# Expert numbers in groups of eight and a reordered routing head in a fused attention and mixture-of-experts kernel

### What does this kernel compute?

```python
xn = layernorm(x)                                  # x: (2, 2048, 128)
xm = xn * time_mix + shift(xn) * (1 - time_mix)
k, v, r = exp(min(xm @ Wk.T, 60)), xm @ Wv.T, xm @ Wr.T
s = (sigmoid(r) * wkv(k * v) / (wkv(k) + 1e-16)) @ Wo.T   # wkv: decaying sum over time
e = argmax(xn @ Wg + bg)                           # one of 8 experts for each token
h = relu(xn @ W1[e] + b1[e])                       # 128 -> 512
g = silu(h @ W2[e] + b2[e])                        # 512 -> 128
out = x + s * g
```

### Which lines change?

Five things change. (1) The expert numbers are read from `etab` eight at a time into registers; TensorE and ScalarE read the next eight four slots ahead. (2) The one-hots are written in views whose last axis is a pair of half-precision elements, with the compared scalar stored twice; `iota_s` and `tokc` get half-precision copies, made by GpSimd. (3) The 32 inverse products run in three parts, each after its part of the one-hots; they come after 8 instead of 12 key, value and receptance products. (4) `b2` is added with one full-precision row of `b2` and a row of ones, where before GpSimd split the biases into three bfloat16 parts and a product over 96 rows added them. (5) Some instructions of the head stand in another order.

```diff
+class Experts:
+    def fetch(self):
+        n = len(self.of)
+        regs = [self.eng.alloc_register(f"{self.name}_{n + i}") for i in range(GROUP)]
+        self.eng.load(regs, self.etab[0:1, n:n + GROUP])
+        self.of += [self.eng.snap(r, donate=True, min_val=0, max_val=E - 1) for r in regs]
+
+    def fetch_for(self, n):
+        if n % GROUP == 0 and n < NS:
+            self.fetch()
...
-INV_AFTER = 3 * NBB
-EARLY = 3 * NBB + 1
+INV_AFTER = 2 * NBB
+EARLY = 3 * NBB
...
             for n in range(SLOTS):
-                e = sp.value_load(etab[0:1, n:n + 1], min_val=0, max_val=E - 1)
+                experts.fetch_for(n)
...
-            pool.wait_ge(ld_bias, 16 * 6)
-
-            step.link(g.tensor_copy(bias_part[:, 0, :, :], bias_nat[:, :, :]))
...
-            g.tensor_tensor(pick2[:, :, :], bias_rows[:, 1, :].unsqueeze(1).to_broadcast([BK, E, P]),
-                            same_row[0:BK, 0:E].unsqueeze(2).to_broadcast([BK, E, P]), ALU.mult
-                            ).then_inc(bias_ready, 1)
...
-            def rows_onehot(h):
-
-                t = slice(h * HN, (h + 1) * HN)
-                return v.tensor_tensor(ohlo[:, t, :], iota_q[:, :].unsqueeze(1).to_broadcast([P, HN, P]),
-                                       lo_h[:, t].unsqueeze(2).to_broadcast([P, HN, P]), ALU.is_equal)
+            pairs = lambda a: a.rearrange("p (j two) -> p j two", two=2).unsqueeze(1)
+            grid_of = lambda a: a.rearrange("p n (j two) -> p n j two", two=2)
+
+            def rows_onehot(n0, n1):
+
+                shape = [P, n1 - n0, P // 2, 2]
+                return v.tensor_tensor(grid_of(ohlo[:, n0:n1, :]), pairs(iota_q[:, :]).to_broadcast(shape),
+                                       lo_h[:, n0:n1, :].unsqueeze(2).to_broadcast(shape), ALU.is_equal)
...
-            v.tensor_tensor(ohhi[:, :, :], is_hi[:, :, :], tokc[:, :].unsqueeze(2).to_broadcast([P, NT, NS]), ALU.mult)
-            rows_onehot(1).then_inc(onehots, 1)
+            shape = [P, NT, NS // 2, 2]
+            step.link(v.tensor_tensor(grid_of(is_hi), pairs(iota_sh[:, :]).to_broadcast(shape),
+                                      hi_h[:, :, :].unsqueeze(2).to_broadcast(shape), ALU.is_equal))
+            v.tensor_tensor(grid_of(ohhi), grid_of(is_hi), tokc_h[:, :, :].unsqueeze(2).to_broadcast(shape),
+                            ALU.mult).then_inc(onehots, 1)
+            rows_onehot(HN, HN + HN // 2).then_inc(onehots, 1)
+            rows_onehot(HN + HN // 2, NT).then_inc(onehots, 1)
...
             copy_xnT(7)
+            mix_here(3)
+            copy_logits(1)
             act.wait_ge(wT_ps, 1)
             s.copy(wT[:, :, :].rearrange("p t d -> p (t d)"), psW[:, :]).then_inc(wT_ready, 1)
-            copy_logits(1)
...
-                e = act.value_load(etab[0:1, n:n + 1], min_val=0, max_val=E - 1)
...
+                experts.fetch_for(n + GROUP // 2)
...
+            for upto, tiles in enumerate((range(HN), range(HN, HN + HN // 2), range(HN + HN // 2, NT)), 1):
+                pe.wait_ge(onehots, upto)
+                for n in tiles:
+                    last = t.matmul(psG[:, 0:NS], ohlo[:, n, :], ohhi[:, n, :], start=(n == 0), stop=(n == NT - 1))
...
-                t.matmul(psYe[n % 2][:, 0:P], ones[0:BK, :],
-                         pick2[:, bass.ds(e, 1), :].rearrange("p o d -> p (o d)"), start=True, stop=False)
+                t.matmul(psYe[n % 2][:, 0:P], ones_row[:, :], b2_row[:, bass.ds(e * P, P)], start=True, stop=False)
...
-                if n + 1 < SLOTS:
-                    picked = expert(n + 1)
+                experts.fetch_for(n + GROUP // 2)
```

More of the change, by code:

```diff
@@ L30 @@
 NS = TURNS * RING
+GROUP = 8
 PROJECT_AFTER = 6
@@ L48 @@
 BQ = E * HC
-BK = 3 * BQ
 class Steps:
@@ L65, in link, with __init__ @@
         self.eng.wait_ge(self.sem, self.n)
+class Experts:
+    def __init__(self, eng, name, etab):
+        self.eng, self.name, self.etab, self.of = eng, name, etab, []
+    def fetch(self):
[6 more added lines that the diff above has]
+            self.fetch()
 def mixture_kernel(nc, x, time_decay, time_first, time_mix, Wk, Wv, Wr, Wo, Wg, bg, W1, b1, W2, b2, out):
@@ L102, in mixture_kernel @@
         lgT = sb("lgT", [P, BATCH, BLK])
[L103 to L106, removed]
+        b1_nat = sb("b1_nat", [BQ, P])
         b1T = sb("b1T", [P, BQ])
-        same_row = sb("same_row", [P, BQ], BF16)
-        pick2 = sb("pick2", [BK, E, P], BF16)
+        b2_row = sb("b2_row", [1, E * P])
+        ones_row = sb("ones_row", [1, P])
         tmix = sb("tmix", [P, 1])
@@ L149, in mixture_kernel @@
         hi_up = sb("hi_up", [P, NT])
-        lo_h = sb("lo_h", [P, NT], F16)
+        lo_h = sb("lo_h", [P, NT, 2], F16)
         tiles_up = sb("tiles_up", [P, E])
@@ L157, in mixture_kernel @@
         base_n = sb("base_n", [P, NT])
-        hi_h = sb("hi_h", [P, NT], F16)
+        hi_h = sb("hi_h", [P, NT, 2], F16)
         iota_s = sb("iota_s", [P, NS])
@@ L162, in mixture_kernel @@
         iota_q = sb("iota_q", [P, P], F16)
+        iota_sh = sb("iota_sh", [P, NS], F16)
         tokc = sb("tokc", [P, NT])
+        tokc_h = sb("tokc_h", [P, NT, 2], F16)
         ohlo = sb("ohlo", [P, NT, P], F16)
@@ L207, in mixture_kernel @@
         ld_bias = sem("ld_bias")
-        bias_clear = sem("bias_clear")
-        same_row_ready = sem("same_row_ready")
         ones_ready = sem("ones_ready")
@@ L214, in mixture_kernel @@
         act_step = sem("act_step")
-        bias_ready = sem("bias_ready")
         dec_ready = sem("dec_ready")
@@ L233, in mixture_kernel @@
         ld_bg = sem("ld_bg")
+        bgp_clear = sem("bgp_clear")
         logits_ps = sem("logits_ps")
@@ L268, in mixture_kernel @@
         stored = sem("stored")
-        NCONST = 14
+        NCONST = 15
         KVR = [(w, c) for b in range(BATCH) for w in range(3) for c in range(b * NBB, (b + 1) * NBB)]
@@ L278, in mixture_kernel @@
         g_v = g_rows[0:TOK, :].rearrange("(n p) d -> p n d", p=P)
-        HALF = NT // 2
+        HALF = HN = NT // 2
         block = ctx.enter_context(nc.Block())
@@ L289, in _ @@
                 sp.dma_start(wnat[:, t, :], w).then_inc(ld_proj, 16)
-            sp.wait_ge(bias_clear, 1)
+            sp.wait_ge(bgp_clear, 1)
             for j in range(TPB):
                 sp.dma_start(bgp[j * 32:j * 32 + E, :], bg.rearrange("(e o) -> e o", o=1)).then_inc(ld_bg, 16)
[L293 to L296, removed]
+            sp.dma_start(b1_nat[:, :], b1.rearrange("e (c h) -> (e c) h", h=P)).then_inc(ld_bias, 16)
+            sp.dma_start(b2_row[:, :], b2.rearrange("(o e) d -> o (e d)", o=1)).then_inc(ld_bias, 16)
             sp.wait_ge(ld_small, 16 * 2)
             sp.wait_ge(ld_proj, 16 * 4)
-            sp.wait_ge(ld_bias, 16 * 6)
+            sp.wait_ge(ld_bias, 16 * 2)
             sp.dma_start(w1[:, :, :], W1.rearrange("e d h -> d e h")).then_inc(ld_w1, 16)
@@ L311, in _ @@
             sp.wait_ge(ld_w1, 16)
+            experts = Experts(sp, "sp_expert", etab)
             for n in range(SLOTS):
-                e = sp.value_load(etab[0:1, n:n + 1], min_val=0, max_val=E - 1)
+                experts.fetch_for(n)
                 if n >= 2:
                     sp.wait_ge(hid_ps, n - 1)
-                sp.dma_start(w1e[n % 2][:, :], w1[:, bass.ds(e, 1), :].rearrange("p o h -> p (o h)")
+                sp.dma_start(w1e[n % 2][:, :], w1[:, bass.ds(experts.of[n], 1), :].rearrange("p o h -> p (o h)")
                              ).then_inc(w1e_in[n % 2], 16)
@@ L341, in _ @@
                             pattern=[[-1, P]], channel_multiplier=1).then_inc(consts, 1)
[L342 to L350, removed]
+            g.memset(bgp[:, :], 0.0).then_inc(bgp_clear, 1)
+            g.memset(ones_row[:, :], 1.0).then_inc(consts, 1)
             step.link(g.memset(wgpad[:, :, :], 0.0))
@@ L370, in _ @@
             g.tensor_scalar(iota_q[:, :], iota_f[:, :], -1.0 / P, None, ALU.mult).then_inc(consts, 1)
-            g.iota(iota_s[:, :], pattern=[[1, NS]], base=0, channel_multiplier=0,
-                   allow_small_or_imprecise_dtypes=True).then_inc(consts, 1)
+            step.link(g.iota(iota_s[:, :], pattern=[[1, NS]], base=0, channel_multiplier=0,
+                             allow_small_or_imprecise_dtypes=True))
+            g.tensor_copy(iota_sh[:, :], iota_s[:, :]).then_inc(consts, 1)
             step.link(g.iota(tokc[:, :], pattern=[[P, NT]], base=-TOK // 2, channel_multiplier=1,
                              allow_small_or_imprecise_dtypes=True))
-            g.tensor_scalar(tokc[:, NT // 2:], tokc[:, NT // 2:], 1.0, None, ALU.add).then_inc(consts, 1)
+            step.link(g.tensor_scalar(tokc[:, NT // 2:], tokc[:, NT // 2:], 1.0, None, ALU.add))
+            g.tensor_copy(tokc_h[:, :, :], tokc[:, :].unsqueeze(2).to_broadcast([P, NT, 2])).then_inc(consts, 1)
             g.iota(padrow[:, :], pattern=[[P, NS]], base=TOK // 2, channel_multiplier=1,
@@ L528, in _ @@
                 normalise_tile()
-            HN = NT // 2
```

(71 more changed lines are left out.)

### What does the profiler show before the change?

One profiled execution on the slowest core, in us unless ns is written; L12 is line 12 of the kernel. 1 busy time (PEld: TensorE's weight loads), 2 busy tenths in 40 slices (PEclk: granted clock), 3 DMA queues, 4 the chain that ended last, 5 costly groups with the idle time before them and its releaser, 6 DMA issues.

```text
span 198.7 us, 3662 instructions
## 1 busy us (share of the span) xinstructions
PE 150.1 (76%) x960; PEld 116.4 (59%) x960; DVE 121.0 (61%) x217; ACT 111.0 (56%) x330; POOL 114.8 (58%) x162
## 2 busy tenths in 40 slices
PE   8999878964997599999974996949884997970000
PEld 3435443423785488787763995849773996960000
DVE  1797699999999994946929769169300000000693
ACT  2439957764545566768934474164435384652550
POOL 6887993018887876876872767738575432441000
PEclk9999999997599889999999699987999799996555
DMA  4936999204233243334332433332334233302997
GB/s 114 294 82 206 358 291 342 75 2 145 81 107 92 92 145 111 133 119 157 111 106 79 150 124 113 109 132 91 137 106 146 79 133 136 133 30 78 295 293 205
DMA packets 28419, 28.49 MB, mean 143 GB/s; under 512 B 3096, under 2 KB 20112, under 8 KB 28400
## 3 DMA queue, kind: packets, MB, share of 16 engines
q1 hardware_dynamic: 25328, 23.14, 36.2%
q0 software_dynamic: 2496, 5.12, 9.2%
q10 hardware_dynamic: 576, 0.01, 0.2%
HBM read 11.27 MB, written 6.75 MB: 91 GB/s over the span
## 4 chain that ended last, share of the span: by engine, by line
PE 47%; DVE 12%; ACT 10%; POOL 7%; DMA 7%; issue 6%; another core or an unknown queue 6%; ACTq 3%; SPq 1%; DVEq 0%; POOLq 0%
PE ps L983 16%; PE ps L970 16%; PE ps L917 4%; ACT ohhi_hidif L784 4%; PE ps L962 2%; PE ps L994 2%; DMA kT<-g_rows 2%; DMA w1e<-w 2%; DVE kT L675 2%; ACTq L780 2%; DVE kT L680 2%; PE ps L879 2%; DMA xg<-xn_rows,gidx 2%; POOL ser L390 1%
## 5 line engine op out<-in xcount | busy, mean ns | idle before, releaser
L784 ACT ACTIVATE ohhi_hidif<-ps,b1T 128x128 f32<-128x128 f32 x156 | 45.2, 383 | 35.9 <-PE ps L970 20.3
L432 POOL DMA_INDIRECT g_rows<-gout,sidx x39 | 42.0, 1076 | 36.4 <-ACT gout L793 30.0
L425 POOL DMA_INDIRECT xg<-xn_rows,gidx x39 | 46.2, 1185 | 24.1 <-DVE gidx L605 12.5
L983 PE MATMUL ps<-w,ohhi_hidif 128*128 x312 | 46.5, 295 | 10.4 <-ACT ohhi_hidif L784 10.4
L970 PE MATMUL ps<-xgT,w1e 128*128 128x128 f32 x312 | 47.2, 300 | 5.2 <-ACT xgT L776 3.6
L983 PEld LDWEIGHTS ps<-w,ohhi_hidif 128*128 128x128 f32 x312 | 40.5, 202 | 16.1 <-issue 15.4
L970 PEld LDWEIGHTS ps<-xgT,w1e 128*128 128x128 f32 x312 | 42.8, 212 | 7.4 <-ACT xgT L776 6.3
L675 DVE TENSOR_TENSOR kT<-kT,xn_sb 128x512 f32<-128x512 f32 x8 | 5.5, 686 | 42.8 <-ACT kT L848 42.7
L917 PE MATMUL ps<-xmT,wT 128*128 128x512 f32 x48 | 24.6, 630 | 6.4 <-DVE xmT L509 3.1
L793 ACT COPY gout<-ps 128x128 f32<-128x128 f32 x39 | 11.2, 288 | 15.1 <-remote 7.6
L655 DVE SCALAR_TENSOR_TENSOR xnT<-ohlo 128x256 f32<-128x256 f32 x8 | 3.3, 409 | 22.2 <-remote 14.1
(11 more groups left out here) (150 smaller groups left out, 207.0 us busy)
## 6 DMA issues: line engine op xcount, KB each, us to landing
w1e<-w SPq DMA_DIRECT2D x39, 256.0 KB
x_sb<-in_L_attn_x SPq DMA_DIRECT2D x8, 256.0 KB, 5.7
w<-in_L_ffn_W SPq DMA_DIRECT2D x1, 2048.0 KB, 9.5
xn_rows<-xn_sb SPq DMA_DIRECT2D x2, 1024.0 KB, 13.5
kT<-g_rows SPq DMA_DIRECT2D x8, 256.0 KB, 5.1
out_x<-kT SPq DMA_DIRECT2D x8, 256.0 KB, 2.7
xg<-xn_rows,gidx POOLq DMA_INDIRECT x39
g_rows<-gout,sidx POOLq DMA_INDIRECT x39
```

Of the source, the lines that this page charges most:

```text
L425: g.indirect_dma_start(xg[j][:, :], None, xn_rows, bass.IndirectOffsetOnAxis(gidx[:, s:s + 1], 0)).then_inc(gathered[j], 16)
L432: g.indirect_dma_start(g_rows, bass.IndirectOffsetOnAxis(sidx[:, s:s + 1], 0), gout[j][:, :], None).then_inc(scattered[j], 16)
L784: last = s.activation(hidT[n % 2][:, cols], psH[n % 2][:, cols], ACT.Relu, bias=b1T[:, bass.ds(e * HC + c, 1)])
L983: last = t.matmul(psYe[n % 2][:, 0:P], hidT[n % 2][:, cols], w2[:, bass.ds(e * HC + c, 1), :].rearrange("p o d -> p (o d)"), start=False, ...
```

### How fast was the old version?

| what | before |
|---|---|
| time, median of 3 runs | 199.34 us (198.97 to 200.29) |
| time of the profiled execution | 200.54 us |
| its span in the profile | 198.7 us |
| granted TensorE clock, mean | 0.903 |
| busy PE / DVE / ACT / POOL | 150.1 / 121.0 / 111.0 / 114.8 us |
| chain that ended last, by engine | PE 47%, DVE 12%, ACT 10%, POOL 7%, DMA 7%, issue 6%, unknown queue 6%, ACT's sequencer 3% |
| ACT before ReLU (L784), idle | 35.9 us, most of it ended by PE's layer 1 |
| first gather starts, last scatter issue ends | 43.96 us, 178.82 us |

### What did the forecast say?

The prediction took VectorE to order the head and late replies between TensorE and ScalarE to set the expert loop. It summed 199.3 - 4.5 (head) - 10 (loop) to about 185 us, range 176 to 195.

### Faster or slower?

The kernel now needs 1.1% less time.

| what | before | after |
|---|---|---|
| time, median of 10 runs each | 198.96 us (197.49 to 201.03) | 197.05 us (195.68 to 201.24) |
| ratio, with 95% interval | | 0.9894 (0.985 to 0.9938) |
| span of the profiled execution (its own time) | 198.7 us (200.54) | 194.2 us (196.05) |
| granted TensorE clock, mean | 0.903 | 0.923 |
| busy PE / DVE / ACT / POOL | 150.1 / 121.0 / 111.0 / 114.8 us | 160.3 / 116.3 / 111.7 / 107.0 us |

The kernel became 1.1% faster, 2.1 us by the ratio. Ratios here leave out executions in a slower state, the medians keep them all, and the profiled execution of before, 200.54 us, is one of the slow ones, so the two spans lie 4.5 us apart and the medians only 1.9 us.

A forecast was written before the change was run, and what follows sets the result against it.

The forecast's parts named there:

- The head: Routing head before the first gather: faster one-hots, split inverse products and an earlier logits copy save 4 to 4.5 us.
- The loop: Expert loop: fewer register loads release part of GpSimd's 30.0 us wait for ScalarE; 10 us shorter, by judgement.
- a few: Expert loop on TensorE: the wider bias product takes a few us back from what fewer loads release.
- case for slower: Expert loop: loads stall nothing, bias row adds 4.7 us, eight-register loads halt engines 1 us per group; 203 us, slower 0.04.

The follow-up runs named there:

- head alone: The kernel before with the new routing head alone, keeping single register loads and the bias product of before: 196.41 us median, ratio 0.977.

### Why the forecast of 185 us was wrong

The main cause of the measured outcome: the new bias product, a single full-precision row, lengthened a steady slot of the expert loop from 2.87 to 3.36 us on TensorE and so took back about two thirds of what the rest of the change gave. With only that row replaced by the 96-row product of before, the kernel took 191.42 us, ratio 0.9693; with the row it takes 197.05 us, ratio 0.9894. With the row padded to 128 rows, 127 of them zero, it took 191.16 us, ratio 0.9646 (0.9296 to 0.9997). By the ratios the row costs 2.1%, about 4 us.

By ratios, of about 199 us:

| part | median | ratio with it | worth by ratio |
|---|---|---|---|
| head alone | 196.41 us | 0.977 | -4.6 us |
| head and group loads | 191.42 us | 0.9693 | -1.5 us more (intervals overlap) |
| head, group loads and bias row (the change) | 197.05 us | 0.9894 | +4.0 us |

The kernels with a part of the change put back ran on a chip where before took 199.76 us; on that of the change it took 198.96. The expert loop, from the first gather to the issue of the last scatter, in one profiled execution of each kernel:

| kernel | loop | TensorE idle in it (loop less its busy time) |
|---|---|---|
| before | 136.1 us | 24.4 us |
| head alone | 137.5 us | 26.0 us |
| head and group loads | 129.4 us | 16.7 us |
| head and bias row, single loads | 141.9 us | 12.3 us |
| head, group loads and bias row (the change) | 135.9 us | 10.1 us |
| the change with the row padded to 128 rows | 130.6 us | 17.5 us |

Point by point:

- The head was forecast at 4 to 4.5 us, by faster one-hots, by splitting the inverse products and by an earlier copy of the logits. The size was right: the first gather came 4.2 us earlier (39.74 against 43.96 us), and the head alone measured 0.977, 4.6 us. The one-hots took 2.9 us in place of 5.3, the products end 0.4 us behind them in place of 1.0, and the first one-hot starts 1.3 us earlier (35.65 against 36.93 us); that the last comes from the copy of the logits is not tested. The half-precision pairs brought 2048 elements from 2.28 to 1.29 us (two calls of 1024) and 1280 from 1.49 to 0.82. The Trainium skill (VectorE: DVE Perf Modes, "The perf-mode tier table") puts a two-tensor operation on 16-bit tensors at twice the rate of one on 32-bit tensors, and not more. The trace agrees in the factor, 1.8 times; but the row one-hot was 16-bit before too and still took 2.28 us, so for it the pairs made the difference and not the type.
- The loop was forecast 10 us shorter, net of "a few" that the wider bias product takes back. This is the step that failed: the loop measured 136.1 us before and 135.9 after. Both halves of that net were mis-sized: the loads gave between 1.5 and 8.1 us, depending on how it is counted, where the forecast needed more than 10, and the row took 4.0 us by the ratios and 6.5 by the loops above. Without the row the kernel would still have stood at about 193 us (0.9693 of 199), 8 us over the forecast.
- The group loads: ScalarE's own load work fell from 17.5 to 3.5 us. With single loads put back, and the row kept, the kernel took 200.8 us (ratio 1.0144 against 0.9894), so they are worth 5 us there. With the 96-row bias product on both sides it is 0.977 against 0.9693, 1.5 us, not told apart from nothing; by the medians 5.0 us, by the loops above 8.1. The forecast expected that fewer loads would release part of the 30.0 us that GpSimd waited for ScalarE. They did: with the old bias product that wait was 30.1 us with single loads and 21.0 us with group loads. With the row it is 29.3 us again.
- The bias row: the forecast's case for slower put it at 0.12 us per slot, 4.7 us in all. A steady slot shows 0.49 us, four times that, and in all 39 slots that would be 19 us; by the ratios about 4 of them reached the end, so that the total is near 4.7 us is luck. The row lengthened the loop by 6.5 us (129.4 to 135.9) while TensorE's idle time in it fell from 16.7 to 10.1 us: part of the row went into stretches where TensorE had waited. The lengths of the loads hardly differ (one of one row took 0.18 us, one of 128 rows 0.19), but the load of one row did not start under the product ahead of it, and the next load came late as well; the second counts for more, 0.36 us against 0.1.
- The same case for slower feared that a load of eight registers halts the engines for 1 us. The load took 0.69 us on ScalarE, and with it the kernel was faster, not slower.
- The Trainium skill (TensorE: Matmul & The Clock Gate, "LDWEIGHTS") says that a weight load takes its time by columns and not by rows. The trace agrees for the length, 0.18 against 0.19 us; what cost here was when the loads start. The same page ("Step-by-step: what each phase is for") lets a load be pulled ahead of a running product where the row groups don't conflict or where it goes to the background buffer. Behind a product of 512 columns the loads of 96 and 128 rows ran 0.43 us ahead of their products and those of one row 0 us, so here the pull-ahead went with the row count, also for loads into rows that the product before them used. Row counts between 1 and 96 were not run.

What stays open: in single slots ScalarE stood 2 to 4 us for layer 1's result (2.99 us at 96.67 us of the trace after, 3.77 us at 126.88 us before) with a releaser that the profile doesn't name. These holes appear with and without group loads and with each form of the row, so they are not what this change moved, and no run tested them.

### What carries over to other kernels?

Price a small product by the step between its neighbours in a stretch with no waits, not by its own record: the 1-row product in place of a 96-row one cost 0.49 us per slot, where the two products' own records differ by 0.26 us (0.48 and 0.22). In this kernel the bias product kept its weight load hidden when it had the 128 rows of its neighbours, and the zero rows did not lengthen the slot: 2.98 us, against 3.36 with a single row. When a change bundles a gain and a cost on the same path, the total hides both: an unchanged loop (136.1 and 135.9 us) was not an untouched one.

### What did the hardware show that was not expected?

- In none of the 39 slots did the weight load of one row go under the product ahead of it; one of 96 or 128 rows did, 0.43 us ahead of its product behind a product of 512 columns and 0.11 us behind one of 128 columns. The steady slots compared here had a granted clock of 1.00.
- The load behind the single row came late too: layer 2's first product followed 0.42 us after the row, 0.06 us after the 96-row product.
- A register load of eight numbers took 0.69 us on ScalarE, one of a single number 0.28 us, and the single one was followed by 0.17 us of register work and check that the group form doesn't show on its line.
